# A graph network's layer norms and self rows: one norm moved a turn, one sum's first term made a transpose

**Profile.** The page is one execution under the profiler, slowest core; times in us unless marked ns, Lnnn a source line. Parts: engine busy times, 40 slices in busy tenths (PEclk is TensorE's granted clock), DMA queues, the critical chain, the costliest instruction groups (busy, mean ns, idle before and its releaser), DMA issues.

```text
span 5341.6 us, 75723 instructions
## 1 busy us (share of the span) xinstructions
PE 4060.4 (76%) x21631; PEld 2499.0 (47%) x21631; DVE 3893.4 (73%) x4090; ACT 1143.5 (21%) x1912; POOL 1940.5 (36%) x2019
## 2 busy tenths in 40 slices
PE   0677558999966776777762888859999999847777
PEld 0677535555544444444441555523333333346666
DVE  2777737767772777677773777759999999857777
ACT  0111113222322222222320122211111111123333
POOL 1000076444107333333104776336666667400000
PEclk9999966656567888888875666669999999979999
DMA  5544367777645544445423776632222222168886
GB/s 98 105 109 102 85 140 192 188 172 175 160 132 121 150 137 129 130 137 151 133 89 95 212 210 207 198 100 60 60 55 65 55 64 55 41 164 212 208 213 175
DMA packets 1242145, 705.56 MB, mean 132 GB/s; under 512 B 1151465, under 2 KB 1155920, under 8 KB 1241700
## 3 DMA queue, kind: packets, MB, share of 16 engines
q1 hardware_dynamic: 984852, 586.81, 40.1%
q0 software_dynamic: 63568, 72.46, 6.6%
q10 hardware_dynamic: 193536, 44.13, 4.2%
HBM read 432.08 MB, written 279.94 MB: 133 GB/s over the span
## 4 chain that ended last, share of the span: by engine, by line
PE 39%; DVE 31%; issue 15%; DMA 4%; SPq 3%; POOL 3%; ACT 2%; ACTq 2%; DVEq 1%; POOLq 0%
DVE C L2387 9%; PE PS L1199 8%; PE PS L1196 6%; PE PS L1215 6%; PE PS L1212 6%; DVE X L2215 3%; DMA messages_d<-GR 3%; POOL GR L879 2%; PE PS L1235 2%; DVE st L1902 2%; PE PS L1398 2%; ACTq L1607 2%; DVE A L2240 2%; DVE A L2205 2%; DVE A L1953 1%
## 5 line engine op out<-in xcount | busy, mean ns | idle before, releaser
L879 POOL DMA_INDIRECT GR<-h_odd,ix x1176 | 1141.6, 971 | 1254.3 <-issue 690.0
L879 POOL DMA_INDIRECT GR<-h_even,ix x784 | 770.9, 983 | 1311.9 <-DVEq L2175 1075.2
L2387 DVE SCALAR_TENSOR_TENSOR C<-X,relcol,PS 128x896 f32<-128x896 f32 x896 | 962.5, 1142 | 61.7 <-PE PS L1398 29.7
L1398 PE MATMUL PS<-C,WR 128*64 128x512 f32 x3584 | 861.4, 606 | 19.1 <-DVE C L2387 17.4
L2185 DVE TENSOR_TENSOR A<-PS,local 128x512 f32<-128x512 f32 x784 | 528.6, 690 | 374.0 <-PE PS L1199 240.9
L1551 ACT ACTIVATE TT<-PS 128x512 f32<-128x512 f32 x448 | 243.7, 544 | 1240.9 <-PE PS L1199 1050.0
L1902 DVE TENSOR_REDUCE st<-H 128x14 f32<-128x896 f32 x280 | 290.5, 1079 | 270.1 <-ACT H L1435 267.5
L1199 PE MATMUL PS<-A 128*64 128x128 f32 x3136 | 363.4, 347 | 162.9 <-DMA A<-messages_d 85.1
L1398 PEld LDWEIGHTS PS<-C,WR 128*64 128x64 f32 x3584 | 213.0, 136 | 541.3 <-DVE C L2387 395.2
L1065 PE MATMUL PS<-ones,A 128*128 128x1 f32 x1568 | 352.0, 353 | 136.1 <-DVE A L1953 132.6
L1199 PE MATMUL PS<-A,WIN 128*64 128x128 f32 x3136 | 372.1, 354 | 70.7 <-DVE A L2185 58.2
(11 more groups left out here) (272 smaller groups left out, 5666.7 us busy)
## 6 DMA issues: line engine op xcount, KB each, us to landing
x_stream<-X SPq DMA_DIRECT2D x84, 896.0 KB, 3.9
X<-x_stream SPq DMA_DIRECT2D x84, 896.0 KB
h_even<-H SPq DMA_DIRECT2D x56, 896.0 KB, 5.4
messages_d<-GR SPq DMA_DIRECT2D x112, 448.0 KB, 6.7
h_odd<-H SPq DMA_DIRECT2D x56, 896.0 KB, 5.7
H<-h_odd SPq DMA_DIRECT2D x56, 896.0 KB
X<-in_x SPq DMA_DIRECT2D x54, 896.0 KB
A<-messages_d SPq DMA_DIRECT2D x896, 32.0 KB
```

The lines of the kernel that those rows point to most:

```text
L879: pool.indirect_dma_start(G[s][:, j * D:(j + 1) * D], None, SOURCE[phase], bass.IndirectOffsetOnAxis(ap=ix[s][:, j:j + 1], axis=0)).then_i ...
L1398: ins = nc.tensor.matmul(to[half * D:(half + 1) * D, :], weights, mask[:, lo:lo + SPLIT], start=r == 0, stop=r == RP - 1 + side)
L2387: v.scalar_tensor_tensor(out=to, in0=kinds, scalar=relcol[:, r:r + 1], in1=(TPS, TPD)[side][:, 0:CW], op0=ALU.is_equal, op1=ALU.mult).then ...
```

**Old kernel.**

| what | value |
| --- | --- |
| median of 3 runs | 5349.64 us |
| profiled execution, span | 5343.4 us, 5341.6 us |
| PE, DVE, ACT, POOL busy | 76%, 73%, 21%, 36% of the span |
| own rows into the sums, layer 0 | first 724.9 us, last 1560.2 us |
| own rows into the sums, layer 1 | first 1663.8 us, last 2806.8 us |

**Reference program.**

```python
h = relu(layernorm(x))                      # h of layer 0
# layer 0: graph convolution; own row is a self loop
u = segment_sum(h[s] * norm, d) @ W0 + b0   # s, d include the loops
x = x + proj(expmap0(u))
h = relu(layernorm(x))                      # h of layer 1
# layer 1
msg = relu(h[src] + edge_attr @ We + be)
z = (1 + eps_gin) * h + segment_sum(msg, dst)
u = relu(z @ W1 + b1) @ W2 + b2
u = where(u >= 0, u, 0.2 * u)
u = (u - mean(u)) / sqrt(var(u) + 1e-5) * gamma + beta   # first norm
x = x + u
h = relu(layernorm(x))                      # second norm: h of layer 2
```

**Modification.** In layer 1 the second norm (sum, centring, squares, variance, scaling) moves from lag 4 to lag 5, its parts are placed between others in the lists of DVE and ACT, the first norm's scaling is split in three parts (`normed`, `shifted`, `joined`), and the block is stored a turn later. In layer 0 the block's own rows enter the sums by a matmul with `is_transpose=True` in place of a plain matmul with the identity. The products that add the bias rows are left as they are.

```diff
--- before.py
+++ after.py
@@ -761,11 +761,11 @@
                         for w in range(GW4):
                             lo = (g * GW4 + w) * D
                             sp.dma_start(WIN[s % 2][:, lo:lo + D], msg_d[bass.ds(at[w], P), :]).then_inc(win_in[s % 2][g].sem, 16)
-                last = 2 if n == 1 else 1
+                last = 2 if n < 2 else 1
 
                 def together():
                     rotate(sp, [(e, -1, 0) for e in tiles] + [(keep_edges, 1, 0), (rows_of(node), AHEAD - 1, 0), (windows, AHEAD - 1, 0),
-                                                              (store(node), AHEAD + (2 if n == 0 else 1), 0)])
+                                                              (store(node), AHEAD + last, 0)])
 
                 def apart():
                     if n == 0:
@@ -773,7 +773,7 @@
                     if extra:
                         rotate(sp, [(e, 0, 0) for e in extra])
                     scatters_landed(edge)
-                    rotate(sp, [(load(node), 0, 0), (store(node), 1 + last, 0)])
+                    rotate(sp, [(load(node), 0, 0), (store(node), 3 if n == 1 else 2, 0)])
 
                 layer(sp, together, apart)
                 for s in range(SLOTS):
@@ -1193,7 +1193,10 @@
                     to = AGG[q % 2][:, c * P:(c + 1) * P]
                     if n < 2:
                         lo = (2 * g + pair) * P
-                        nc.tensor.matmul(to, H[s][:, lo:lo + P], (ident if n == 0 else ident_eps)[:, 0:P], start=True, stop=False)
+                        if n == 0:
+                            nc.tensor.matmul(to, H[s][:, lo:lo + P], ident[:, :], start=True, stop=False, is_transpose=True)
+                        else:
+                            nc.tensor.matmul(to, H[s][:, lo:lo + P], ident_eps[:, 0:P], start=True, stop=False)
                     for w in range(2):
                         t = 2 * pair + w
                         ins = nc.tensor.matmul(to[w * D:(w + 1) * D, :], WIN[s % 2][:, (g * GW4 + t) * D:(g * GW4 + t + 1) * D],
@@ -1616,9 +1619,10 @@
                             t[3], third]
                 if n == 1:
                     h, r = [hiddens(q) for q in range(4)], [results(1, q) for q in range(4)]
-                    (square, root), (square2, root2) = norm_parts(1), norm_parts(1, 2)
-                    return [(attribute_tiles, 0, 0), t[0], h[0], t[1], square, r[0], h[1], root, first, t[2], r[1], h[2], second, t[3], square2,
-                            r[2], h[3], root2, r[3], third, (message_tiles, 0, 0)]
+                    square, root = norm_parts(1)
+                    square2, root2 = ((part, AHEAD + 2, 0) for part, _, _ in norm_parts(1, 2))
+                    return [square2, (attribute_tiles, 0, 0), t[0], h[0], root2, t[1], r[0], square, h[1], root, first, t[2], second, r[1],
+                            t[3], h[2], r[2], h[3], r[3], (message_tiles, 0, 0), third]
                 if n == 2:
                     square, root = norm_parts(2)
                     return [degrees(2), t[0], first, t[1], square, second, t[2], root, third, t[3]]
@@ -2236,9 +2240,11 @@
                 rstd("node1", k, s, 2 * s + 1)
                 u = hidden_rows(s)
                 step(v.tensor_tensor(rows(u), rows(C[s % 2]), spread(stat(s, 0), NI), ALU.mult))
+
+            def shifted(k, s, i):
+                u = hidden_rows(s)
                 for part, op in ((SIDE[:, 384:448], ALU.mult), (SIDE[:, 448:512], ALU.add)):
                     step(v.tensor_tensor(rows(u), rows(u), part.unsqueeze(1).broadcast_to([P, NI, D]), op))
-                joined(k, s, i)
 
             def by_h_rows(q):
                 lo, width = QUARTERS[q]
@@ -2277,8 +2283,10 @@
                             (shortened, late, 4), o[6]]
                 if n == 1:
                     u_sum, u_center = (totals(hidden_rows), late, 1), (centers(hidden_rows), late, 2)
-                    return [o[0], o[1], (bend, late, 1), o[2], u_sum, o[3], u_center, o[4], var, o[5], (normed, late, 5), x_sum, o[6],
-                            x_center, (second_variance, late, VARIANCE_STEPS), (second_give, late, 2)]
+                    x_sum, x_center = ((part, late + 1, steps) for part, _, steps in (x_sum, x_center))
+                    return [o[0], x_sum, o[1], x_center, (bend, late, 1), o[2], u_sum, (second_variance, late + 1, VARIANCE_STEPS), o[3],
+                            u_center, (second_give, late + 1, 2), o[4], var, o[5], (normed, late, 2), (shifted, late, 2), o[6],
+                            (joined, late, 1)]
                 if n == 2:
                     return [o[0], o[1], scaled(2), o[2], (joined, late, 1), o[3], x_sum, o[4], x_center, o[5], var, o[6], give]
                 return [o[0], o[1], (weigh, 0, 1), (bend_sum, late, 1), o[2], o[3], by_h_rows(0), (bend_product, late, 1), o[4], o[5],
```

**Forecast.** The prediction took layer 0 as bound by TensorE and layer 1 by a loop of waits. It summed 5350 - 112 (layer 0) - 170 (layer 1) to about 5070 us, range 4980 to 5190 us.

**After the run.** The edit saved 1.2% of the run time.

The changed kernel takes 5287.11 us (median of 4 runs) against 5347.82 us for the kernel before on the same chip: ratio 0.9882, 95% interval 0.9845 to 0.9918. It is faster by about 60 us; 280 us were forecast.

The account below looks back on a forecast made before the run.

Parts of the forecast that it names:

- most of that wait goes, and the one-hots are spread more evenly: Layer 1: with sums a turn after centring, most of PE's 8.9 us a turn wait for the second norm's one-hot goes.
- The size of 35.5 us: Layer 1's turn was to fall from 42 to 35.5 us, 28 x 6.5 = 182 us in all.
- The 3 us set aside for ScalarE: Layer 1: ScalarE, starting its turn on the later squares in order, may give back 3 us of the gain.
- TensorE's work was the bound: Layer 0: PE busy 124.59 of 134 us at a granted clock of 0.55 was taken to limit the turn.
- The price of a transpose: Layer 0: 0.24 us each at the lower clock against 0.73 us for the pair; fourteen save about 7 us a turn.
- The clock: Layer 0: granted 0.55, near the lower of two levels; a transpose there was estimated at twice its 0.12 us.
- The extra turn at the end of layer 1: End of layer 1: one more half-filled turn, costing some 12 us of the 182 us gain.
- The strongest way to a slower end: ScalarE delays copies of sums, layer 1's turn 45 us; DMA keeps layer 0 at 30 us: about 5410 us; slower 0.05.

**Why the prediction was wrong.**

The direction held, the size did not: 280 us were forecast and 60 measured. Both halves missed, the layer 1 half by more.

**Main cause: in layer 1 the new order left a loop through VectorE (DVE), TensorE and ScalarE closed, and a sum of waits does not show it.** The forecast took 6.5 us off a turn of 42 us: most of DVE's wait for the squares of the second norm, some 8 us a turn, would go once other DVE work stood between that norm's centring and its sums, and ScalarE would give back 3 us. The turn went from 41.91 to 40.73 us.

After the change the last one-hot of a block (the tile that TensorE needs for the block's last sums), made behind the two steps of gamma and beta, 4.07 us, starts a tail of TensorE and ScalarE work of 12 us, and that block's leaky step (`where(u >= 0, u, 0.2 * u)`) in the next turn waits at its end. Only about 9 us of DVE work lie beside that tail, so a new wait of about 3 us stands at the leaky step. The wait for squares fell only from 8.1 to 3.7 us a turn and lies after the leaky step, where it lengthens the loop. That this loop is the bound was shown by moving single items: with that one-hot made ahead of gamma and beta, and no other edit, the turn fell to 35.41 us and the kernel took 5115.81 us (one execution; 26 of the 171 us less lie in layer 0, which the edit does not touch); with the second squares taken ahead of ScalarE's message tiles and last window loads the turn fell to 37.68 us and the kernel took 5197.5 us. Neither removes any work.

The step that failed is "most of that wait goes, and the one-hots are spread more evenly". It took the wait for a matter of DVE's order, sums too close behind the centring. In the turn read from the trace before, the squares' input was ready 5.4 us before they started, because in ScalarE's list they stood behind a copy that waited 12.86 us for TensorE, which had waited 8.68 us for the last one-hot. Other DVE work behind the centring does not shorten that tail. (This is read from the trace; no run changed that place alone in the kernel before.) TensorE's wait for one-hots did shrink, but only from 8.9 to 6.2 us a turn. Nor do the priced terms give the forecast: 8.1 us less 3 is 5.1 us, and the rest of the 6.5 had no price. The size of 35.5 us was within reach: the kernel with the one-hot moved is at 35.41 us, by another step than the forecast named. The 3 us set aside for ScalarE was about right as a wait (3.7 us a turn were left), but the new wait at the leaky step was not in the sum.

**Layer 0: TensorE's work was the bound, as forecast.** Without the four bias products a block, the changed kernel's turn fell from 29.35 to 25.49 us. But the transposes of the own rows were forecast to bring a turn from 31 to 27 us; it went from 30.12 to 29.35 us, and to 28.83 us with the transposes alone (5310.59 us, ratio 0.9944). Two terms were mis-sized, and one was left out:

- The price of a transpose. The forecast took 0.12 us, measured in a row of transposes in layer 3, doubled it for the lower clock, and saved 14 x 0.49 = 7 us a turn. Between products with windows one takes 0.41 us at the lower clock and 0.26 us at the higher, against 0.73 and 0.42 us for the pair of instructions that it replaces: 14 x 0.32 = 4.5 us or 14 x 0.16 = 2.2 us. Of its 7 us the forecast booked only 4, without a price for the discount; that these 4 lie near the measured prices is chance.
- The clock. It was read as a fixed state; over the layer's 27 turns it was 0.62 before and 0.56 after (0.58 with the transposes alone). PE's busy time fell from 745.3 to 705.7 us. If busy time goes as one over the clock, 705.7 x 0.56 / 0.62 = 637 us is an estimate for the old clock, so 68 of a possible 108 us were given back. That is an upper estimate, as the pair's price between the two levels went only from 0.73 to 0.42 us. Each clock is that of one execution, and four kernels with the same layer 0 had 0.56 to 0.60, so how much of the fall is the change's own stays open. The transposes themselves need not be the reason: with the own rows left out altogether the clock was 0.58 too, and without the bias products 0.69.
- TensorE's idle time. The forecast had no term for it. Over the 27 turns it rose from 67.9 to 86.7 us, 0.7 us a turn, about half of the 1.5 us a turn by which the busy time fell. In the 500 us from 900 on, TensorE's waits for DVE's one-hots rose from 35.9 to 60.8 us.

The Trainium skill, page "TensorE: Matmul & The Clock Gate", section "Part 4: PE-mode transpose", states that the full rate does not engage for transpose-mode matmuls. The trace differs as far as it goes: transposes at 0.26 us from start to start ran in layer 0 in a stretch whose granted clock was 0.98 (1200 to 1210 us). It agrees in so far as the clock over the layer was about the same with them (0.56 to 0.60 in the four kernels that keep the bias products) as with nothing in their place (0.58).

**The extra turn at the end of layer 1** was set at a cost of 12 us. From the last leaky step to layer 2's first scaled block it is 109.9 us before and 113.9 us after: 4 us more.

**The strongest way to a slower end**, ScalarE held behind the squares and a turn of 45 us, half came about: it cost DVE the 3.7 us a turn that were left of the wait for squares, but other waits had gone, and the turn was 40.73 us. Layer 0 did stay near the 30 us that went with it, at 29.35 us, but DMA was not what held it there: with the bias products left out the turn was 25.49 us and DMA's share rose from 0.72 to 0.82.

**What to carry to other kernels.**

When a wait is taken out of a pipelined turn, follow the loop through all engines once more in the new order: from the last thing an engine hands out in a turn to the first thing it needs back in the next. If less work of its own lies between them than the others need, the wait comes back there. Hand out early what starts the longest tail (here one one-hot, 5.3 us a turn), and price an instruction in the mix of its neighbours and at the clock of its stage, not in a row of its own kind.

**What the runs showed of the hardware.**

- A 128 x 128 f32 transpose took 0.12 us from start to start in a row of its kind (layer 3, kernel before, granted clock 1.00), and 0.26 us between products with 64-column windows (layer 0, changed kernel, 0.98).
- Less TensorE work went with a granted clock that moved both ways, in one execution each: own rows as transposes or left out, 0.62 to between 0.56 and 0.60; bias products left out of the kernel with transposes, 0.56 to 0.69.
- The same layer 0 took 792.4, 778.3, 775.7 and 766.2 us for 27 turns in four kernels that differ only in layer 1, at clocks of 0.56, 0.58, 0.58 and 0.60: the stage's time varied by 3% with nothing changed in it, and went with the clock.
